# Attention and experts on one core: a joined first projection, its first heads written and read ahead, projections beside the experts one group earlier

## The chip, the cores and the metric

One core of a Trainium2 chip runs the whole program. The metric is the device time of one execution in microseconds.

## The reference

The input x is 4 batches of 1024 tokens with 128 channels. Three layers follow each other: a block of attention and experts ("ffn"), plain attention with rotary embedding, and the same block again with the same weights.

```python
def ffn(x):                                   # EPS = 1.19e-7, 16 heads of 8
    h = rms(x, n1_w)
    q, k, v = rms(heads(h @ wq.T), qn_w), rms(heads(h @ wk.T), kn_w), heads(h @ wv.T)
    ao = softmax(causal(q @ k.T * 8 ** -0.5)) @ v @ wo.T;  ao[..., :32] = 0
    x = x + ao;  xf = rms(x, n2_w)
    wts = top-2 of 4 of softmax(xf @ gate_w.T), scaled to a sum of 1
    moe = sum of wts[e] * expert_e(xf);  moe[..., :32] = 0
    return x + moe
x = x + 0.5 * ffn(layernorm(x))
x = x + attention(layernorm(x))               # 16 heads, rms on q and k, rope, no causal mask
x = x + 0.5 * ffn(layernorm(x))
```

## The kernel before

The program is written engine by engine, with semaphores set by hand. Attention runs in 12 cycles, one a layer and batch (4 of the first ffn layer, 4 of plain attention, 4 of the second ffn layer), and a cycle in 4 rounds of 4 heads. A round walks over blocks of 128 keys by 512 queries, the steps n (12 in a causal round, 16 in a full one). In a step TensorE makes scores (L571) into three pairs of PSUM banks, ScalarE takes the exponential into `probs` (L764), the diagonal blocks of causal rounds are masked by VectorE (L1098, L1101) or, for the steps in `POOL_MASKS`, by GpSimd (L1529), and TensorE multiplies by V (L548) into `O_sums`. The values of a step come four units of scores after it. At the end of a half of the queries VectorE transposes the sums (`take_sums`, L1065), before TensorE may write them again, and divides.

Queries and keys are split into three bf16 parts: upper (`HI`), middle and low. They lie with the channel on the partition in `QS`. DMAs write them as rows to HBM (`q_rows`, `k_rows`; L404) with a row of shifts (L423), and read them back for each round as 56 rows for two pairs of heads (`EQ`, `EK`; L411). All these DMAs are issued by SyncE in the order of its program.

Beside the rounds of one cycle, the projections of the next batch run as "fills": X (transposes the normalised tile), Q0 and Q1 (queries and keys, L458), V (L463), QT and KT (transposes of queries and keys, L472), each for two halves of 512 tokens (the last number). TensorE executes a fill at one of four turns of a round (`TURNS`: n = 2, 6, 9, 11 in causal rounds), VectorE drains it (`drain`). GpSimd squares (L1462), VectorE reduces (L943), ScalarE gives a first root through log and exp (L719, L726), VectorE refines it by one Newton step (`better_root`, L880 to L884), GpSimd scales (L1471) and, for plain attention, adds the rotated parts (L1486). QT and KT are split: upper part, rest, middle part by VectorE (L1004 to L1010, L977), low part by GpSimd (`low`, L1502).

Layer normalisation and the rms behind it need two scales of a row, `rstd` and `rr`, each by such a root, one after the other (`rows_1`, `rows_2`, `rows_3`).

At the start there is nothing to run beside: the first projection uses the same fills, in the order of `ALONE`, each in a bank of its own. After the attention of an ffn layer come 8 expert groups of 512 tokens (`experts`): 15 hidden products (L629), then 4 down-projections (L641), with the next group's normalisation, transposes (L607) and router among them. In the first expert layer the fills of the first batch of plain attention stand at four places of a group: `BESIDE[(group, place)]`. Their bank is one, so a fill waits until the one before is drained.

## Time and profile before

| | us |
|---|---|
| median of 3 runs | 1556.21 |
| lowest, highest | 1554.65, 1557.73 |
| the profiled execution | 1555.96 |
| its span, first to last instruction | 1553.9 |
| TensorE busy | 1439.7 (93%) |
| ScalarE busy | 1265.5 (81%) |
| VectorE busy | 796.6 (51%) |
| GpSimd busy | 317.6 (20%) |

TensorE's matmuls are pipelined, so that its busy time is an upper figure. The shares are means over stages with different limits: a start without exponentials up to 58.9, causal rounds, expert groups to 570.4, full rounds to about 1061, causal rounds and expert groups again. In rows of the profile PE is TensorE, PEld its weight load, DVE VectorE, ACT ScalarE, POOL GpSimd, SPq SyncE's queue of DMAs.

### The profile page before, as it was taken

How to read it: one execution, taken by the hardware profiler on the slowest of the kernel's cores; microseconds unless marked ns; L12 is line 12 of the kernel's file. 1: busy time of each engine (PE TensorE's matmuls, PEld its weight loads, DVE VectorE, ACT ScalarE, POOL GpSimd, SP SyncE). 2: the span in 40 equal slices, each digit the busy share in tenths (PEclk: the TensorE clock that was granted, in tenths of full speed). 3: DMA queues.
4: the chain of work that ended last, by engine and by line, in shares of the span. 5: the costliest groups of instructions: out<-in, count | busy, mean ns of one | idle time of the engine just before them, and what ended most of it. 6: DMA issues, size and time to landing. Idle time of an engine off the chain costs nothing.

```text
span 1553.9 us, 27359 instructions
## 1 busy us (share of the span) xinstructions
PE 1439.7 (93%) x10368; PEld 540.2 (35%) x10368; DVE 796.6 (51%) x2108; ACT 1265.5 (81%) x1588; POOL 317.6 (20%) x455
## 2 busy tenths in 40 slices
PE   3499999999999979999999999999999999999999
PEld 2122222225656542212222222222232222365656
DVE  5676766354566732332342252246777664455553
ACT  0499999996564539999999999999899999856564
POOL 5433433000002310320230231113333420000000
PEclk8699999999999979999999999999999999999999
DMA  4433333200000130131121121031414241000000
GB/s 143 136 90 111 97 83 110 74 21 1 1 1 1 41 90 25 48 108 25 45 92 44 45 87 49 25 106 50 132 49 138 60 138 49 1 8 14 8 14 14
DMA packets 67583, 92.11 MB, mean 59 GB/s; under 512 B 6128, under 2 KB 43248, under 8 KB 67312
## 3 DMA queue, kind: packets, MB, share of 16 engines
q1 hardware_dynamic: 67440, 90.25, 19.8%
q8 instruction: 84, 1.38, 0.4%
q14 instruction: 59, 0.48, 0.1%
HBM read 48.55 MB, written 41.68 MB: 58 GB/s over the span
## 4 chain that ended last, share of the span: by engine, by line
PE 50%; ACT 23%; issue 17%; DVE 6%; POOL 2%; DMA 1%; ACTq 0%; DVEq 0%; SPq 0%; POOLq 0%
ACT probs L764 23%; PE PS L629 16%; PE PS L548 12%; PE PS L571 7%; PE PS L641 7%; PE PS L458 3%; PE PS L463 1%; PE PS L598 1%; PE PS L613 1%; DVE oT L1065 1%; PE PS L472 1%; PE PS L453 1%; DMA q_rows<-QS 1%; PE PS L476 1%; DMA EK<-k_rows 0%
## 5 line engine op out<-in xcount | busy, mean ns | idle before, releaser
L764 ACT ACTIVATE probs<-PS 128x1024 f32<-128x1024 f32 (+2 forms) x1152 | 1021.3, 1064 | 45.2 <-PE PS L571 31.6
L548 PE MATMUL PS<-probs,V 128*9 128x512 f32 (+3 forms) x5120 | 588.8, 532 | 21.4 <-DVE oT L1065 16.8
L571 PE MATMUL PS<-EQ,EK 64*128 64x512 bf16 (+3 forms) x2560 | 392.4, 354 | 55.0 <-DMA EK<-k_rows 24.6
L571 PEld LDWEIGHTS PS<-EQ,EK 64*128 64x128 bf16 x2560 | 100.3, 93 | 552.5 <-ACT probs L764 482.9
L803 ACT ACTIVATE probs<-PS 128x512 f32<-128x512 f32 x208 | 122.1, 597 | 145.1 <-PE PS L629 144.7
L1065 DVE STREAM_TRANSPOSE oT<-PS 128x512 f32<-128x512 f32 x96 | 68.7, 715 | 237.4 <-PE PS L548 236.9
L629 PE MATMUL PS<-probs,w_ffn 128*128 128x512 f32 x320 | 148.2, 602 | 0.0
L548 PEld LDWEIGHTS PS<-probs,V 128*9 128x9 f32 x5120 | 77.2, 88 | 191.9 <-issue 140.8
L629 PE MATMUL PS<-QS,w_ffn 128*128 128x512 f32 x288 | 135.3, 596 | 0.0
L1462 POOL TENSOR_TENSOR turn_a<-nq 128x256 f32<-128x256 f32 x96 | 60.4, 659 | 360.3 <-DVE nq L989 359.6
L710 ACT ACT_TABLE_LOAD x78 | 100.1, 1283 | 27.5 <-DVE lm L1154 21.9
L641 PE MATMUL PS<-w_ffn,probs 128*128 128x96 f32 x1024 | 119.9, 275 | 0.0
L641 PEld LDWEIGHTS PS<-w_ffn,probs 128*128 128x128 f32 x1024 | 117.6, 192 | 1.6 <-issue 1.4
L1101 DVE TENSOR_TENSOR probs<-probs,seen 128x512 f32<-128x512 f32 x128 | 96.5, 754 | 15.2 <-ACT probs L764 14.9
L1529 POOL TENSOR_SCALAR_AFFINE_SELECT probs<-probs 128x512 f32<-128x512 f32 (+1 forms) x74 | 42.2, 576 | 278.1 <-ACT probs L764 278.1
L1502 POOL TENSOR_TENSOR QS<-rest,QS 128x512 bf16<-128x512 f32 x48 | 55.7, 1161 | 200.0 <-DVE QS L977 200.0
L1305 DVE SCALAR_TENSOR_TENSOR x_all<-PS,w,x_all 128x96 f32<-128x96 f32 x256 | 63.4, 310 | 63.6 <-PE PS L641 62.1
L1471 POOL TENSOR_TENSOR nq<-nq,ri 128x256 f32<-128x256 f32 x96 | 64.1, 698 | 144.5 <-DVE marked L868 144.5
L629 PEld LDWEIGHTS PS<-probs,w_ffn 128*128 128x128 f32 x320 | 60.1, 193 | 68.8 <-issue 64.2
L989 DVE COPY nq<-PS 128x512 f32<-128x512 f32 x48 | 32.9, 688 | 87.2 <-PE PS L458 87.0
L629 PEld LDWEIGHTS PS<-QS,w_ffn 128*128 128x128 f32 x288 | 52.3, 190 | 57.0 <-issue 54.8
L1098 DVE TENSOR_TENSOR probs<-probs,seen 128x512 f32<-128x512 f32 (+1 forms) x74 | 46.2, 635 | 43.0 <-ACT probs L764 43.0
(133 smaller groups left out, 1002.0 us busy)
## 6 DMA issues: line engine op xcount, KB each, us to landing
EQ<-q_rows SPq DMA_DIRECT2D x96, 224.0 KB
EK<-k_rows SPq DMA_DIRECT2D x96, 224.0 KB
q_rows<-QS SPq DMA_DIRECT2D x24, 384.0 KB, 3.1
k_rows<-QS SPq DMA_DIRECT2D x24, 384.0 KB, 2.9
q_rows<-QS SPq DMA_DIRECT2D x24, 256.0 KB, 2.3
k_rows<-QS SPq DMA_DIRECT2D x24, 256.0 KB, 2.3
q_rows<-QS SPq DMA_DIRECT2D x24, 128.0 KB, 1.7
k_rows<-QS SPq DMA_DIRECT2D x24, 128.0 KB, 1.7
```

Source lines behind the costliest of these rows:

```text
L548: ins = nc.tensor.matmul(O_sums[BLOCK * h:BLOCK * h + D + 1, off:GW], V[:, k % 2, i, HH * (r % HGS) + h, :], probs[:, slot, col:col + GW - ...
L571: ins = nc.tensor.matmul(PS[:, unit.bank + j, col:col + w], EK[rows_of, r % 2, pair, i * P:(i + 1) * P], EQ[rows_of, r % 2, pair, c * GW + ...
L629: ins = nc.tensor.matmul(PS[:, u % H_RING, :], w_ffn[:, a:a + P], rhs, start=(k == 0), stop=(k == halves - 1))
L641: ins = nc.tensor.matmul(PS[:, 3 + e % OE_RING, j * OUTC:(j + 1) * OUTC], hid[source][:, k, j * P:(j + 1) * P], wffn(f"down{e}", k, MASKED ...
L710: act.preload_act_table_set(name)
L764: nc.scalar.activation(probs[:, unit.slot:unit.slot + unit.banks, 0:unit.width], PS[:, unit.bank:unit.bank + unit.banks, 0:unit.width], AC ...
L803: nc.scalar.activation(hid[name][:, half, :], PS[:, u % H_RING, :], ACT.Silu if name == "w1" else ACT.Gelu).then_inc(s["hid_act"], 1)
L1065: v.transpose(oT[:, c, :], O_sums).then_inc(s["o_turned"], 1)
L1101: ins = v.tensor_tensor(block, block, seen[:, :].unsqueeze(1).unsqueeze(1).broadcast_to([P, 2, 2, P]), ALU.min)
L1305: ins = v.scalar_tensor_tensor(mine, PS[:, 3 + e % OE_RING, j * OUTC:(j + 1) * OUTC], w05[par][:, j, e:e + 1], mine, ALU.mult, ALU.add)
L1462: ins = nc.gpsimd.tensor_tensor(sq[:, j * 2 * C:(j + 1) * 2 * C], tile, tile, ALU.mult)
L1471: ins = nc.gpsimd.tensor_tensor(tile, tile, ri8[:, 2 * H * j:2 * H * (j + 1)].unsqueeze(2).broadcast_to([P, 2 * H, D]), ALU.mult)
```

## The change

1. The first projection is written apart (`project_first`). Both halves of 512 tokens have buffers and banks of their own, so that they follow each other without sharing. ScalarE evicts the transposes, squares, and makes upper and middle parts; VectorE reduces, scales straight from PSUM and makes the rests; GpSimd makes only the low parts. The value projections come last. The check of the gains (`over`) stands ahead of them on VectorE.
2. The parts of the first four heads (32 partitions, `AHEAD`) of batch 0 are written first, the last of them by ScalarE's queue. The first round's queries are read by SyncE and its keys by ScalarE as soon as these have landed. The other 96 partitions (`BEHIND`) are written after that, and the second round's reads wait for them.
3. GpSimd's fills of `EQ`, `EK` and `SH` go by 32-bit words, half as many elements, and all constants of GpSimd come first.
4. The two row scales of an ffn layer come from one root of 16 columns; `rows_3` is gone.
5. In causal rounds GpSimd also masks step 3; KT of half 0 goes from the first turn of round 2 to its second, V of half 1 from there to round 3 (rounds counted from 0), and the refinement of a half's root from step 4 to step 5, behind `take_sums`.
6. Beside the experts the fills begin at group 3 instead of 4, and QT and KT stand at places 2 and 3 of groups 5 and 6 instead of 0 and 1 of groups 6 and 7.

```diff
+AHEAD, BEHIND = slice(0, HH * D), slice(HH * D, P)
...
-POOL_MASKS = (0, 11)
+POOL_MASKS = (0, 3, 11)
...
-IN_MASKED_ROUNDS = (("X", 0), ("Q0", 0), ("Q1", 0), ("V", 0), ("X", 1), ("Q0", 1), ("Q1", 1), ("QT", 0), ("KT", 0), ("V", 1),
-                    ("QT", 1), ("KT", 1))
+IN_MASKED_ROUNDS = (("X", 0), ("Q0", 0), ("Q1", 0), ("V", 0), ("X", 1), ("Q0", 1), ("Q1", 1), ("QT", 0), None, ("KT", 0),
+                    ("QT", 1), ("KT", 1), ("V", 1))
...
-BESIDE = {(4, 0): "X0", (4, 1): "Q00", (4, 2): "Q10", (4, 3): "V0", (5, 0): "X1", (5, 1): "Q01", (5, 2): "Q11", (5, 3): "V1",
-          (6, 0): "QT0", (6, 1): "KT0", (7, 0): "QT1", (7, 1): "KT1"}
+
+BESIDE = {(3, 0): "X0", (3, 1): "Q00", (3, 2): "Q10", (3, 3): "V0", (4, 0): "X1", (4, 1): "Q01", (4, 2): "Q11", (4, 3): "V1",
+          (5, 2): "QT0", (5, 3): "KT0", (6, 2): "QT1", (6, 3): "KT1"}
...
+        def write(eng, k, a, w, rows_of=slice(0, P), signal=None):
+
+            eng.wait_ge(s["qs_ready"], 4 * k + 2 * a + w + 1)
...
+                eng.dma_start(of[k % 2, rows_of, lo:hi, tokens], source).then_inc(written if signal is None else signal, 16)
...
+        def read(eng, r, w):
...
+            def shifts_of(k):
                 sp.wait_ge(s["sh_ready"], k + 1)
-                if k == 0:
-                    sp.wait_ge(constant, 16 * 4)
                 shifts = q_rows[k % 2, :, SHIFT, :].rearrange("(h d) t -> h d t", d=D)
                 for part in range(2):
                     sp.dma_start(shifts[:, part, :], SH[k % 2][H * part:H * (part + 1), :]).then_inc(written, 16)
+
+
+            sp.wait_ge(constant, 16 * 4)
+            for a, w in ((0, 0), (0, 1), (1, 0)):
+                write(sp, 0, a, w, AHEAD, written_ahead)
+            shifts_of(0)
+            sp.wait_ge(written_ahead, 16 * 12)
+            sp.wait_ge(written, 16 * 2)
+            read(sp, 0, 0)
+            for a in range(2):
+                for w in range(2):
+                    write(sp, 0, a, w, BEHIND)
+            for k in range(CYCLES):
+                if k:
+                    for a in range(2):
+                        for w in range(2):
+                            write(sp, k, a, w)
+                    shifts_of(k)
                 sp.wait_ge(written, 16 * WRITES * (k + 1))
                 for r in range(HGS * k, HGS * (k + 1)):
                     if r >= 2:
                         sp.wait_ge(s["s_ready"], plan.last_unit[r - 2, len(STEPS[causal_of(r - 2)]) - 1] + 1)
-                    for w in range(2):
-                        read(r, w)
+                    if r:
+                        for w in range(2):
+                            read(sp, r, w)
...
-                if n == 0:
+                if n == 0 and k:
...
+            def project_first():
+
+                pe.wait_ge(loaded, 16 * 4)
+                for a in range(2):
+                    pe.wait_ge(first["hn"], a + 1)
+                    for j in range(G):
+                        ins = nc.tensor.transpose(PS[:, a, j * P:(j + 1) * P], first_hn[a][:, j, :], ident[:, :])
+                    ins.then_inc(first["x"], 1)
+                pe.wait_ge(consts, N_EARLY)
+                for a in range(2):
+                    pe.wait_ge(first["hnT"], a + 1)
+                    for t in range(G):
+                        ins = nc.tensor.matmul(PS[:, 2 + 2 * a + t // 2, t % 2 * 2 * C:(t % 2 + 1) * 2 * C],
+                                               first_hnT[a][:, t * P:(t + 1) * P], wffn("qkv")[:, 0:2 * C], start=True, stop=True)
+                    ins.then_inc(first["q"], 1)
+                for a in range(2):
+                    pe.wait_ge(first["scaled"], a + 1)
+                    for w in range(2):
+                        for j in range(G):
+                            ins = nc.tensor.transpose(PS[:, (6, 7, 0, 1)[2 * a + w], j * P:(j + 1) * P],
+                                                      nq[:, G * a + j, w * C:(w + 1) * C], ident[:, :])
+                        ins.then_inc(first["turned"], 1)
+                for a in range(2):
+                    for j in range(G):
+                        ins = nc.tensor.matmul(PS[:, 2 + a, j * C:(j + 1) * C], first_hnT[a][:, j * P:(j + 1) * P],
+                                               wffn("qkv")[:, 2 * C:3 * C], start=True, stop=True)
+                    ins.then_inc(first["v"], 1)
+
+            project_first()
...
+            def rows_root(k):
+                ways = 2 if LAYERS[k // B][1] else 1
+                return ("rows", k), ve[:, 0:ways, :].rearrange("p a t -> p (a t)"), ways * TB
...
+            def copy_turned(a):
+                act.wait_ge(first["x"], a + 1)
+                nc.scalar.activation(first_hnT[a], PS[:, a, :], ACT.Copy).then_inc(first["hnT"], 1)
+
+            def squares(a):
+                act.wait_ge(first["q"], a + 1)
+                nc.scalar.activation(first_sq[a].rearrange("p (b c) -> p b c", b=2), PS[:, 2 + 2 * a:4 + 2 * a, :],
+                                     ACT.Square).then_inc(first["squares"], 1)
+
+            def high(a, w):
+                act.wait_ge(first["turned"], 2 * a + w + 1)
+                if w:
+                    act.wait_ge(consts, N_EARLY)
+                bank = PS[:, (6, 7, 0, 1)[2 * a + w], :]
+                nc.scalar.activation(QS[0][:, w, HI, a * GW:(a + 1) * GW], bank, ACT.Copy,
+                                     scale=gain_k[:, :] if w else 1.0).then_inc(first["high"], 1)
+
+            def middle(a, w):
+                act.wait_ge(first["rest"], 2 * a + w + 1)
+                nc.scalar.activation(QS[0][:, w, MID, a * GW:(a + 1) * GW], rest[:, w, :], ACT.Copy).then_inc(first["middle"], 1)
+
+            copy_turned(0)
+            copy_turned(1)
+            squares(0)
+            squares(1)
             root(*half_root(0, 0))
+            high(0, 0)
             root(*half_root(0, 1))
-            root(*rows_root(1, "ve"))
-            root(*rows_root(1, "t3"))
+            high(0, 1)
+            middle(0, 0)
+            middle(0, 1)
+            high(1, 0)
+            high(1, 1)
+            middle(1, 0)
+            middle(1, 1)
+            write(act, 0, 1, 1, AHEAD, written_ahead)
+            act.wait_ge(written_ahead, 16 * 12)
+            act.wait_ge(constant, 16 * 4)
+            read(act, 0, 1)
+            root(*rows_root(1))
...
+                    step(v.tensor_scalar(ve[:, 1, :], nv, (1.0 + FFN_EPS) / C, LN_EPS * FFN_EPS, ALU.mult, ALU.add))
+                    settle()
+                v.tensor_scalar(ve[:, 0, :], nv, 1.0 / C, LN_EPS, ALU.mult, ALU.add).then_inc(s["v_ready"], 1)
...
-                        if projects and hg in (1, 2) and n == (4 if causal else 9):
+                        if projects and hg in (1, 2) and n == (5 if causal else 9):
...
+            def scale_first(a):
+
+                v.tensor_tensor(nq[:, G * a:G * (a + 1), :].rearrange("p j (h d) -> p (j h) d", d=D),
+                                PS[:, 2 + 2 * a:4 + 2 * a, :].rearrange("p b (h d) -> p (b h) d", d=D),
+                                ri8[:, :].unsqueeze(2).broadcast_to([P, P, D]), ALU.mult).then_inc(first["scaled"], 1)
+
+            def rest_first(a, w):
+                m = 2 * a + w
+                dve.wait_ge(first["high"], m + 1)
+                if m >= 2:
+                    dve.wait_ge(s["qs_ready"], m - 1)
+                bank, of_high = PS[:, (6, 7, 0, 1)[m], :], QS[0][:, w, HI, a * GW:(a + 1) * GW]
+                if w:
+                    v.scalar_tensor_tensor(rest[:, w, :], bank, gain_k[:, :], of_high, ALU.mult,
+                                           ALU.subtract).then_inc(first["rest"], 1)
+                else:
+                    v.tensor_tensor(rest[:, w, :], bank, of_high, ALU.subtract).then_inc(first["rest"], 1)
+
+            reduce_half(0, 0)
+            root_half(0, 0)
+            scale_first(0)
+            reduce_half(0, 1)
+            rest_first(0, 0)
+            root_half(0, 1)
+            scale_first(1)
+            rest_first(0, 1)
+            rest_first(1, 0)
+            rest_first(1, 1)
+            dve.wait_ge(cleared, 5)
+            for a in range(2):
+                dve.wait_ge(first["v"], a + 1)
+                v.tensor_copy(V[:, 0, G * a:G * (a + 1), :, 0:D],
+                              PS[:, 2 + a, :].rearrange("p (j h d) -> p j h d", j=G, h=H)).then_inc(first["v_used"], 1)
+            maxima(0)
...
                             low(k, 1, 1)
+                        if projects and hg == 2:
+                            low(k, 0, 0)
+                        mask(r, 3)
...
-            nc.gpsimd.memset(EQ[:, :, :, :], 0.0).then_inc(cleared, 1)
+
+            two_ones = float(np.array([0x3F803F80], np.uint32).view(np.float32)[0])
+            nc.gpsimd.memset(EQ[:, :, :, :].rearrange("p a b c -> p (a b c)").bitcast(F32), 0.0).then_inc(cleared, 1)
+            nc.gpsimd.memset(EK[:, :, :, :].rearrange("p a b c -> p (a b c)").bitcast(F32), two_ones).then_inc(cleared, 1)
             for k in range(2):
-                nc.gpsimd.memset(SH[k][:, :], 0.0).then_inc(cleared, 1)
+                nc.gpsimd.memset(SH[k][:, :].bitcast(F32), 0.0).then_inc(cleared, 1)
             nc.gpsimd.memset(V[:, :, :, :, D:D + 1], 1.0).then_inc(cleared, 1)
```

What moves, as the built programs have it. GpSimd's queue at the start before: EK, EQ, SH and V are filled, then it squares (`turn_a`), scales (`nq`), and makes low parts (`QS`).

```order
L1556 MEMSET EK 128x4096
L1557 MEMSET EQ 128x4096
L1559 MEMSET SH 32x1024 x2
L1560 MEMSET V 128x256
...
L1462 TENSOR_TENSOR turn_a<-nq 128x256 x4
L1471 TENSOR_TENSOR nq<-nq,ri 128x256 x4
L1462 TENSOR_TENSOR turn_a<-nq 128x256 x4
L1471 TENSOR_TENSOR nq<-nq,ri 128x256 x4
L1502 TENSOR_TENSOR QS<-rest,QS 128x512 x4
```

And of the change:

```order
L1678 MEMSET EQ 128x2048
L1679 MEMSET EK 128x2048
L1681 MEMSET SH 32x512 x2
L1682 MEMSET V 128x256
L1683 MEMSET later 128x128
L1684 MEMSET seen 128x128
...
L1621 TENSOR_TENSOR QS<-rest,QS 128x512 x4
L1609 TENSOR_SCALAR h_all<-x_all,rstd_hr,nmr 128x128 x8
```

The squares and scalings have left GpSimd's queue. VectorE in the third round of the first cycle before, from one transposition of sums (the second half of the round before) to the next (this round's first half):

```order
L1065 STREAM_TRANSPOSE oT<-PS 128x512
L1101 TENSOR_TENSOR probs<-probs,seen 128x4x128
L1098 TENSOR_TENSOR probs<-probs,seen 128x4x128
L1101 TENSOR_TENSOR probs<-probs,seen 128x2x256
L1004 TENSOR_SCALAR QS<-PS,gain_k 128x512
L1006 SCALAR_TENSOR_TENSOR rest<-PS,gain_k,QS 128x512
L977 CAST QS<-rest 128x512
...
L880 TENSOR_TENSOR better<-guess 128x128
L882 SCALAR_TENSOR_TENSOR better<-better,var 128x128
L884 SCALAR_TENSOR_TENSOR ri<-better,guess 128x128
L868 MEMSET marked 128x1
L1065 STREAM_TRANSPOSE oT<-PS 128x512
```

And of the change:

```order
L1161 STREAM_TRANSPOSE oT<-PS 128x512
L1197 TENSOR_TENSOR probs<-probs,seen 128x4x128
L1194 TENSOR_TENSOR probs<-probs,seen 128x4x128
L1169 RECIPROCAL rc<-oT 128x16
L1171 TENSOR_TENSOR y_all<-oT,rc 128x16x8
L1161 STREAM_TRANSPOSE oT<-PS 128x512
L963 TENSOR_TENSOR better<-guess 128x128
```

One mask, the three operations of KT and the refinement no longer stand between the two. TensorE in the expert groups before, around the start of group 6 (`nq` is transposed by QT and KT):

```order
L641 MATMUL PS<-w_ffn,probs 128x96 x16
L629 MATMUL PS<-QS,w_ffn 128x512 x4
L472 MATMUL PS<-ident,nq 128x128 x4
L629 MATMUL PS<-probs,w_ffn 128x512 x4
...
L607 MATMUL PS<-ident,QS 128x128 x4
L472 MATMUL PS<-ident,nq 128x128 x4
L641 MATMUL PS<-w_ffn,probs 128x96 x8
```

And of the change, at the end of group 5:

```order
L631 MATMUL PS<-ident,QS 128x128 x4
L665 MATMUL PS<-w_ffn,probs 128x96 x8
L653 MATMUL PS<-probs,w_ffn 128x512 x2
L637 MATMUL PS<-w_ffn,QS 128x4 x4
L496 MATMUL PS<-ident,nq 128x128 x4
L665 MATMUL PS<-w_ffn,probs 128x96 x8
L496 MATMUL PS<-ident,nq 128x128 x4
L665 MATMUL PS<-w_ffn,probs 128x96 x16
```

The two transposes of half 0 have moved from the head of group 6 to the tail of group 5, with one down-projection between them.

## Rows read from the trace of the kernel before

**Rows 1.** Windows, the start: busy us of each engine, granted clock, DMA share

```profile
0.00:58.90 58.90, 12.89 (x60) 10.27 (x62) 37.71 (x135) 4.20 (x13) 28.79 (x41) 0.75 0.55 176
```

**Rows 2.** Timeline of the start: start us, us, engine, line, operation, count

```profile
0.80 3.51 POOL L1556 MEMSET EK<- 128x4096 bf16 x1 [0.29 <-POOLq L1617]
...
6.65 1.13 DVE L896 TENSOR_SCALAR mean<-msum 128x8 f32<-128x8 f32 x1
...
12.38 1.11 DVE L935 TENSOR_SCALAR hn<-x_all,mean,hr 128x128 f32<-128x128 f32 x4
...
15.51 3.78 PE L458 MATMUL PS<-w_ffn,hnT 128*128 128x256 f32 x8 [0.78 <-DVE hnT L986]
...
42.27 1.15 POOL L1502 TENSOR_TENSOR QS<-rest,QS 128x512 bf16<-128x512 f32 x1 [0.76 <-DVE QS L977]
...
58.94 3.56 ACT L764 ACTIVATE probs<-PS 128x1024 f32<-128x1024 f32 x4 [4.32 <-PE PS L571]
```

**Rows 3.** Chain that ended last, in the start: start us, us, what

```profile
20.11 2.33 POOL turn_a L1462 x4
...
26.20 2.39 POOL nq L1471 x4
...
30.91 1.23 DVE red L943
...
51.50 6.75 DMA EK<-k_rows
```

**Rows 4.** Timeline of SyncE's queue, start: issue of DMAs

```profile
38.22 1.34 SPq L404 DMA_DIRECT2D q_rows<-QS  x3
...
47.37 0.81 SPq L423 DMA_DIRECT2D q_rows<-SH  x2
50.25 0.77 SPq L411 DMA_DIRECT2D EQ<-q_rows  x2
```

**Rows 5.** Windows, DMA share and GB/s: writing q_rows and k_rows, then reading

```profile
42.00:44.00 2.00, 0.00 (x0) 0.00 (x0) 2.00 (x10) 0.00 (x0) 1.73 (x2) 0.50 0.99 343
54.00:56.00 2.00, 0.00 (x0) 0.00 (x0) 1.25 (x8) 0.42 (x2) 0.00 (x0) 0.50 0.94 207
```

**Rows 6.** ScalarE's timeline, first cycle: in brackets the idle time before

```profile
92.47 7.93 ACT L764 ACTIVATE probs<-PS 128x1024 f32<-128x1024 f32 x9 [0.65 <-PE PS L571]
...
108.26 3.35 ACT L764 ACTIVATE probs<-PS 128x1024 f32<-128x1024 f32 x4 [1.92 <-PE PS L571]
```

**Rows 7.** Timelines of VectorE and TensorE, third round of the first cycle

```profile
101.72 0.75 DVE L1004 TENSOR_SCALAR QS<-PS,gain_k 128x512 bf16<-128x512 f32 x1
...
105.02 0.28 DVE L880 TENSOR_TENSOR better<-guess 128x128 f32<-128x128 f32 x1
...
105.99 0.71 DVE L1065 STREAM_TRANSPOSE oT<-PS 128x512 f32<-128x512 f32 x1
...
106.85 1.05 PE L548 MATMUL PS<-probs,V 128*9 128x512 f32 x8 [1.72 <-DVE oT L1065]
```

**Rows 8.** ScalarE's timeline, ninth cycle: second root of the row scales

```profile
1123.77 0.21 ACT L719 ACTIVATE log<-t 128x8 f32<-128x8 f32 x1 [1.27 <-DVE t L918]
```

**Rows 9.** TensorE's timeline, expert groups 6 and 7, and the next scores

```profile
515.57 0.63 PE L472 MATMUL PS<-ident,nq 128*128 128x128 f32 x4 [2.40 <-POOL nq L1486]
516.03 3.60 PE L629 MATMUL PS<-probs,w_ffn 128*128 128x512 f32 x8
...
546.12 1.09 PE L472 MATMUL PS<-ident,nq 128*128 128x128 f32 x4 [3.29 <-POOL nq L1486]
547.00 6.11 PE L629 MATMUL PS<-probs,w_ffn 128*128 128x512 f32 x8
...
575.32 1.46 PE L571 MATMUL PS<-EQ,EK 64*128 64x512 bf16 x6 [4.92 <-DMA EK<-k_rows]
```

**Rows 10.** Timeline, end of the expert groups: SyncE's queue and VectorE

```profile
568.93 0.77 SPq L411 DMA_DIRECT2D EQ<-q_rows  x2
...
570.44 0.99 DVE L1305 SCALAR_TENSOR_TENSOR x_all<-PS,w,x_all 128x96 f32<-128x96 f32 x4 [0.79 <-PE PS L641]
```

More of the change, by code:

```diff
@@ L80 @@
             "hid_act", "hid_dve", "oe_ready", "oe_used")
+FIRST_SEMS = ("hn", "x", "hnT", "q", "squares", "scaled", "turned", "high", "rest", "middle", "v", "v_used")
 SEMS = ("hn_ready", "t_ready", "t_free", "rows_ready", "squares_ready", "reduced", "v_ready", "log_done", "root_ready",
@@ L188, in fills_of @@
         if LAYERS[cycle // B][1]:
[L189 to L190 removed]
+            fills = {divmod(n, 4): (what[0], k, what[1]) for n, what in enumerate(IN_MASKED_ROUNDS) if what}
         else:
@@ L751, in roots_at @@
                     if n == (4 if causal else 1):
-                        return rows_root(k, "ve")
-                    if LAYERS[k // B][1] and n == (7 if causal else 9):
-                        return rows_root(k, "t3")
+                        return rows_root(k)
                 return None
@@ L1241, in work_after @@
                         rows_2(k)
-                    if two and (r, turn) == ((3, 2) if causal else (3, 3)):
-                        rows_3(k)
                     if (r, turn) == (3, 3) and LAYERS[(cycle + 1) // B][1]:
@@ L1499, in low @@
                 m = 4 * k + 2 * a + w
-                pool.wait_ge(s["split_step"], 2 * m + 2)
+                if k:
+                    pool.wait_ge(s["split_step"], 2 * (m - 4) + 2)
+                else:
+                    pool.wait_ge(first["middle"], m + 1)
                 of = QS[k % 2][:, w, :, a * GW:(a + 1) * GW]
@@ L1568, in _ @@
                                     pattern=[[1, P]], channel_multiplier=-1).then_inc(cleared, 1)
+            for a in range(2):
+                for w in range(2):
+                    low(0, a, w)
+            copy_rows(0)
             attend(0, B)
```

271 lines of the change are left out of this document (126 added, 145 removed).

## The prediction

> **What bounds the kernel now.** I read the page's 40 slices first, then the windows by stage, the chain and the timelines of the places where ScalarE stops. The span is 1553.9 us. Up to 58.9 us, before the first exponential, TensorE is busy 12.89 us and ScalarE 4.20 [rows 1]: a chain through all engines, every wait of which counts. Then 16 causal rounds (to 347), the expert groups (to 570.4), 16 full rounds (to 1061), 16 causal rounds and the expert groups again. In the rounds ScalarE's exponentials bound, with short gaps where TensorE brings scores late [rows 6]; in the groups TensorE's own matmuls bound, and it stops where they wait for a projection [rows 9].
>
> **Start.** Here nearly everything is rewritten. Before, VectorE starts normalising at 12.38 [rows 2], GpSimd squares and scales (2.33 and 2.39 us a half) [rows 3], VectorE makes both upper parts of four transposes, and GpSimd's last subtraction starts at 42.27 and ends at 43.42 [rows 2]. SyncE then waits for the stabiliser's signal (shift copies issued at 47.37), and issues the first reads at 50.25 [rows 4]. I rebuild the chain with the prices of rows:
> - One root for both row scales instead of two in series drops nine small steps (three operations, two activations, three of Newton, one product). The row of such a step shows 0.21 [rows 8]: 1.9 us. The mean took 1.13 us for 8 columns where a 128-column operation takes 0.28 [rows 2, 7]; it ended at 7.78, where the second of two fills of 3.51 us that GpSimd began at 0.80 ends [rows 2]. The fills now have half the elements; I take 1.4 us for this and its like on the next steps (bounds 0 and 2). Normalising starts at 12.4-1.9-1.4 = 9.1, and TensorE at 10.2 instead of 13.5.
> - Four transposes 1.1, ScalarE's copy 0.6, the first half's four QK matmuls. Eight records took 3.78 us at mostly the lower clock [rows 2], a matmul being two records: 3.8. So half 0 is there at 15.7 and half 1, at the higher clock, at about 17.6.
> - ScalarE squares from PSUM, 1024 wide, 0.9 us (four activations of that width in 3.56) [rows 2]. Bounds for this unseen form: 0.6, half a reduction of that width [rows 3], and 1.5, twice VectorE's 512 columns [rows 7]. VectorE reduces and makes the variance in 1.5 (1.23 the reduction) [rows 3]: 18.2. The second squares stand ahead of the root on ScalarE and end at 18.6; log and exp 0.7, Newton 1.0 (105.02 to 105.99) [rows 7], scale from PSUM 1.4 (twice the 0.75 of 512 columns) [rows 7]: 21.8. GpSimd's 2.33, its wait and 2.39 are gone.
> - Half 1 queues behind it on VectorE: reduction 1.5 to 23.3, log and exp 24.0, Newton 25.0, scale 26.5, transposes 27.2. Then upper part 0.6 twice on ScalarE, rest 0.75, middle part 0.6, GpSimd's 1.15 [rows 2]: the last of four is ready at 31.7 against 43.42.
> - The value projections now come behind, and SyncE gets the stabiliser's signal at about 32, since the check of the gains was moved ahead; it waits for nothing longer. ScalarE issues the last three ahead-writes in 1.3 us (as SyncE did) [rows 4]; landing takes another 2.1 (47.37+0.81 to 50.25) [rows 4]: 35.1 against 50.25.
> - From first read issued to first score took 8.0 us here (50.25 to 51.50+6.75) [rows 3, 4], but 6.4 at the second attention (568.93 to 575.32) [rows 9, 10]. Now Q and K are issued by two queues and the second round's reads are not behind them: 6.4, so scores at 41.5 and the first exponential at 42.3 against 58.94 [rows 2].
>
> **Gain at the start 16.6 us** (bounds 12, with the unseen forms dear and 8.0 for the reads, and 19). Hidden work: constants, statistics of the other rows, row scales of batch 1 and normalising, some 10 us of VectorE from 31.6, end at 42, before TensorE wants them in the first round; without that cover, each late us costs one.
>
> The Trainium skill ("DMA: Bandwidth & Descriptors", section "Issuing engines are not separate DMA queues") says that DMAs issued by ScalarE and SyncE run on the same 16 engines and interleave, so that a second issuer saves only the issue time. No row of before shows two issuers. It speaks against the last step, and by it the reads would cost up to 3 us more: the K read on ScalarE's queue may share with the 96-partition writes behind SyncE's Q read. That is the first rival below.
>
> **Causal rounds.** In each of the six cycles that project beside them (three a layer) one gap of 1.92 stands in the third round [rows 6]. TensorE waits 1.72 us for the transposition of the sums [rows 7], because VectorE is late: ahead of it stand the third head mask, K's upper and middle part (0.75+0.75+0.43) and the root's refinement, which starts at 105.02 and ends as the transposition starts at 105.99 [rows 7]. The change puts the mask on GpSimd, K one place later, the root behind the transposition: 0.7+1.9+1.0 = 3.6 us earlier, more than 1.72. V moves to the fourth round, where it had no fill; a fill in the crowded place of round two costs ScalarE 0.65 [rows 6], and I charge 0.3 for it (bounds 0 and 0.65). 6 x (1.92-0.3) = 9.7 us (bounds 6 and 12). ScalarE is the bound of the round, so each of its gaps is on the path.
>
> **Row scales in the cycles.** Six cycles lose a root of two small activations, about 0.1 us each of ScalarE's time between exponentials: 1.2. One waited 1.27 for its input and is gone [rows 8]. The added operation makes the first root 0.2 later in four cycles. 1.2+1.3-0.8 = 1.7 us (0 to 4).
>
> **Expert groups.** Projections for the second attention move one group ahead, and Q, K half 0 from places 0 and 1 of group 6 to places 2 and 3 of group 5. TensorE's waits of 2.40 and 3.29 us for GpSimd's rotation disappear: nearly a whole group then lies between the rotation and the transpose. After the second wait the clock was at the lower level, eight records taking 6.11 against 3.60 [rows 9]: 2.5 more. Together 8.2. Given back: Q and K now lie one down-projection apart in the same bank. K's fill waits until VectorE has drained Q (two operations of about 0.75, after the logits) [rows 7], which I put at 0.8 us each, twice; and half 1's scale on GpSimd now stands behind the low part of K (1.15 and 2.39) [rows 2, 3], so VectorE's rotation, then the next group's outputs, come about 0.6 to 1 late. 8.2-2.4 = 5.8, say 6 (2 to 9).
>
> **Second attention's start.** The last down-projection ends at 570.40 and the first score runs at 575.32, 4.92 later, for the reads issued at 568.93 [rows 9, 10]. With the projections done a group earlier these land 20 us before. Next in line are the experts' sums, the last from 570.44 to 571.43 [rows 10], needed only by the third unit. Scores start at 570.6: 4.7, and 0.3 for the clock that no longer falls: 5 us (3 to 6.5).
>
> **Sum.** 16.6+9.7+1.7+6+5 = 39. The profiled execution took 1555.96 (span 1553.9 and 2.06 around it), the median of the runs is 1556.21, so the two agree. 1555.96-39 = 1517.
>
> **Rivals.**
> 1. The postponed writes bite. 96 partitions are 2.4 MB, 7 us at 343 GB/s, and the first reads 0.9 MB, 4.4 us at 207 [rows 5]. If K's read is interleaved with them it lands up to 3 us later. The second round's reads must wait for all of them: begun at 36, all is written at about 49.5 (7+4.4, and 2.1 to land) and read by 56 to 57.5, wanted at 59. A slip of 5 us in either stalls. Against it: SyncE's Q read is ahead of the writes on its queue, and their issue takes 6 us. Gives 1520 to 1524. Chance 0.13.
> 2. VectorE becomes the bound of the groups: K's wait and the late rotation repeat in groups 4 to 6 and eat the 6 us. Against: VectorE has a free stretch early in each group. 1523. Chance 0.09.
> 3. Slower. Mask 3 waits on GpSimd's queue in all 32 causal rounds, ahead of it the low parts of Q and K (1.15) [rows 2], which wait for VectorE. It decides from 1.3 us of ScalarE's idle a round: 32 x 1.3 = 42, more than the 39 gained; at 1.5 the time is 1517+48 = 1565. Against: the value products of that step come four units, about 3.7 us, after its exponential, and only two rounds of four have a low part there. The skill ("SBUF — State Buffer") describes the port pair that GpSimd and VectorE share as an exclusive lock; by that, moving a mask frees VectorE of less than its length; the mean that ended with GpSimd's fill agrees [rows 2]. Chance 0.03.
> 4. The change doesn't do what it says, since the first round waits for something else (a table load, the constants): within 0.2% of before. 0.01.
>
> Forecast as summed: 0.74.
>
> **Numbers.** 0.2% of the time, 3.1 us, is about what a measurement can tell from no change. Faster 0.96, same 0.01, slower 0.03. The bounds added would give 1505 to 1533; independent errors of 3.5, 3, 2, 3.5 and 1.5 make about 6, and the two first rivals lie above: 1507 to 1527.
>
> **What would show it.** First exponential at 42 (41 to 46). No wait of TensorE for the second round's K. Gap of 1.92 gone from the third rounds, none over 0.7 in the fourth. No wait of TensorE for the rotation in the groups, short ones before K's transposes. First exponential of the second attention within 1 us of the last down-projection. Wrong would be: exponentials before 40 or after 47, or a stall of several us 17 us behind the first.

## The result and the profile after

The changed kernel took 1521.74 us, median of 4 runs (1520.78 to 1522.86), against 1555.73 for the kernel before in runs beside it (1554.65 to 1557.73): ratio 0.978, 95% interval [0.9763, 0.9797]. The forecast was 1517 with a range of 1507 to 1527. The profiled execution took 1520.78, its span is 1519.1 against 1553.9: 34.8 us less, where the sum was 39.

Windows by stage of the profile after, to be held against [rows 1]. Columns: stretch, its length, busy time of each engine, granted clock (1.00 is the upper level), share of the DMA engines, GB/s.

```profile
core 0: us, PE busy (x) PEld busy (x) DVE busy (x) ACT busy (x) POOL busy (x), PEclk, DMA share, GB/s
0.00:42.10 42.10, 14.31 (x60) 11.91 (x62) 27.25 (x109) 11.04 (x21) 14.55 (x25) 0.78 0.60 190
42.10:328.60 286.50, 272.74 (x2491) 76.52 (x2487) 164.67 (x353) 272.05 (x339) 92.12 (x137) 0.99 0.32 89
328.60:544.60 216.00, 212.29 (x1016) 137.16 (x1012) 132.11 (x456) 120.59 (x179) 27.43 (x36) 1.00 0.09 24
```

| term | forecast | by stage boundaries of the two traces |
|---|---|---|
| start | 16.6 | 58.94 to 42.11: 16.8 |
| causal rounds and row scales | 9.7 + 1.7 | 288.70 to 286.50, 285.10 to 281.80: 5.5 |
| expert groups | 6 | 222.8 to 216.0: 6.8 |
| second attention's start | 5 | 5.6 to 0.6 between the last down-projection and the exponential: 5.0 |

One term missed, by half. The four rows sum to 34.1 of the 34.8; the full rounds, which no row holds, took 485.6 before and 484.9 after.

**Start.** The timeline, for [rows 2 to 4]; columns: start, duration, engine, line, operation, tiles, shapes, count, idle time ahead and what ended it.

```profile
8.86 1.11 DVE L1478 TENSOR_SCALAR hn<-x_all,mean,rstd_hr 128x128 f32<-128x128 f32 x4
...
14.77 1.02 ACT L883 ACTIVATE turn_a<-PS 128x1024 f32<-128x1024 f32 x1 [1.96 <-PE PS L716]
...
19.07 1.22 DVE L1505 TENSOR_TENSOR nq<-PS,ri 128x1024 f32<-128x1024 f32 x1
...
28.28 2.27 POOL L1621 TENSOR_TENSOR QS<-rest,QS 128x512 bf16<-128x512 f32 x2 [0.79 <-ACT QS L896]
...
35.00 1.66 SPq L369 DMA_DIRECT2D EQ<-q_rows  x2
35.00 1.66 ACTq L369 DMA_DIRECT2D EK<-k_rows  x2
...
40.76 2.21 SPq L362 DMA_DIRECT2D q_rows<-QS  x3
...
41.47 1.46 PE L595 MATMUL PS<-EQ,EK 64*128 64x512 bf16 x8 [11.09 <-DMA EK<-k_rows]
...
42.11 1.02 ACT L811 ACTIVATE probs<-PS 128x1024 f32<-128x1024 f32 x1 [4.89 <-PE PS L595]
```

Normalising begins at 8.86 (forecast 9.1), the last low part ends at 30.55 (31.7), the reads are issued at 35.00 (35.1), the scores run 6.47 later (6.4). The postponed writes were issued beside the reads, up to 45, and between 43 and 75, where the second round starts, TensorE waits for no landing.

**Third and fourth causal round.** ScalarE's gaps, for [rows 6]. The first row, from the kernel before, is a small gap behind the 1.92. The others are of the kernel after: the 0.65 of round two, then two new ones.

```profile
111.78 10.42 ACT L764 ACTIVATE probs<-PS 128x1024 f32<-128x1024 f32 x12 [0.18 <-PE PS L571]
```

```profile
75.92 7.93 ACT L811 ACTIVATE probs<-PS 128x1024 f32<-128x1024 f32 x9 [0.65 <-PE PS L595]
...
94.01 8.42 ACT L811 ACTIVATE probs<-PS 128x1024 f32<-128x1024 f32 x10 [0.98 <-PE PS L595]
...
103.06 1.94 ACT L811 ACTIVATE probs<-PS 128x1024 f32<-128x1024 f32 x2 [0.64 <-PE PS L595]
```

The 1.92 and the 0.18 are gone, but 0.98 and 0.64 stand in their place in all six cycles. Behind the 0.98, VectorE's timeline and the waiting value product:

```profile
88.50 0.69 DVE L1197 TENSOR_TENSOR probs<-probs,seen 128x512 f32<-128x512 f32 x1
...
89.75 0.74 DVE L1100 TENSOR_SCALAR QS<-PS,gain_k 128x512 bf16<-128x512 f32 x1
90.53 0.75 DVE L1102 SCALAR_TENSOR_TENSOR rest<-PS,gain_k,QS 128x512 f32<-128x512 f32 x1
91.31 0.47 DVE L1073 CAST QS<-rest 128x512 bf16<-128x512 f32 x1
91.70 0.68 DVE L1197 TENSOR_TENSOR probs<-probs,seen 128x512 f32<-128x512 f32 x1
...
92.44 0.62 PE L572 MATMUL PS<-probs,V 128*9 128x256 f32 x8 [0.98 <-DVE probs L1197]
```

K's three parts now lie between the masks of steps 5 and 7, so the second mask, not the transposition, is late.

**Groups and second attention**, for [rows 9, 10]. TensorE's timeline, with ScalarE's first exponential as its last row; the last down-projection ends at 544.6, just ahead of the scores.

```profile
488.12 0.66 PE L496 MATMUL PS<-ident,nq 128*128 128x128 f32 x4 [0.48 <-DVE rest L1106]
...
502.19 1.13 PE L622 MATMUL PS<-w_ffn,yT 128*128 128x96 f32 x8 [1.26 <-DVE yT L1178]
...
516.83 0.66 PE L496 MATMUL PS<-ident,nq 128*128 128x128 f32 x4 [0.48 <-DVE rest L1106]
...
544.71 0.61 PE L595 MATMUL PS<-EQ,EK 64*128 64x512 bf16 x4
...
545.19 1.02 ACT L811 ACTIVATE probs<-PS 128x1024 f32<-128x1024 f32 x1 [3.81 <-PE PS L665]
```

The waits of 2.40 and 3.29 for the rotation are gone and the clock stays at its upper level. K's fills wait 0.48 twice (forecast 0.8), the outputs of the next group 1.26 (0.6 to 1). One more wait for VectorE, 1.46 in group 4, stood at the same place of group 5 before.

### The profile page after: what moved, and what is told of

Same layout as the page of the kernel before. It is cut to its first block, busy times and chain, and to the rows that moved or that the text cites. A ratio compares the mean times of both kernels' runs of the same rounds, so it can differ in the third digit from the quotient of the medians.

```text
span 1519.1 us, 27267 instructions
## 1 busy us (share of the span) xinstructions
PE 1436.0 (95%) x10368; PEld 541.1 (36%) x10368; DVE 756.3 (50%) x2014; ACT 1270.0 (84%) x1584; POOL 323.1 (21%) x471
## 4 chain that ended last, share of the span: by engine, by line
PE 32%; ACT 19%; issue 13%; DVE 2%; ACTq 0%; POOL 0%; POOLq 0%; DVEq 0%
ACT probs L811 19%; PE PS L653 10%; PE PS L572 7%; PE PS L595 5%; PE PS L665 5%; PE PS L482 2%; PE PS L487 1%; PE PS L500 1%; PE PS L622 0%; PE PS L637 0%; PE PS L496 0%; DVE QS L1104 0%; DVE rest L1106 0%; ACT guess L778 0%; PE PS L477 0%
## 5 line engine op out<-in xcount | busy, mean ns | idle before, releaser
L1646 POOL TENSOR_SCALAR_AFFINE_SELECT probs<-probs 128x512 f32<-128x512 f32 (+1 forms) x106 | 63.2, 600 | 301.6 <-ACT probs L811 301.6
L1577 POOL TENSOR_TENSOR turn_a<-nq 128x256 f32<-128x256 f32 x88 | 55.6, 661 | 327.2 <-DVE nq L1085 326.5
L1586 POOL TENSOR_TENSOR nq<-nq,ri 128x256 f32<-128x256 f32 x88 | 60.9, 721 | 141.0 <-DVE marked L951 141.0
L1197 DVE TENSOR_TENSOR probs<-probs,seen 128x512 f32<-128x512 f32 x96 | 72.7, 757 | 16.3 <-ACT probs L811 15.8
```

The source lines that it names most:

```text
L1197: ins = v.tensor_tensor(block, block, seen[:, :].unsqueeze(1).unsqueeze(1).broadcast_to([P, 2, 2, P]), ALU.min)
L1586: ins = nc.gpsimd.tensor_tensor(tile, tile, ri8[:, 2 * H * j:2 * H * (j + 1)].unsqueeze(2).broadcast_to([P, 2 * H, D]), ALU.mult)
L1646: ins = nc.gpsimd.affine_select(out=block, in_=block, compare_op=ALU.is_ge, fill=0.0, base=0, pattern=[*([0, some] for some in block.shape ...
```

## Experiments

Each kernel is the changed one with the edit shown. "Gaps" are those of ScalarE over 0.3; "low part" is the place of GpSimd's low part of K's half 0, ahead of its scaling of half 1 or behind it. "Cycle" is the time from the 0.65 gap of the first round to the same gap one cycle on, in the first causal layer (57.58 to 129.44 in the profile after). It repeats within 0.1 us from cycle to cycle, while the medians of the kernel before differ between sets of runs by up to 1.9 us (1555.12 to 1557.03), so the cycle decides where two times lie close. The start varies too: in the profiles of the ten other kernels below that share the start of the changed one, the first exponential came at 42.5 to 43.3, once at 44.4, and at 42.1 in that of the changed one.

| kernel | K, V places | mask 3 on | root | low part | gaps, third and fourth round | cycle | time |
|---|---|---|---|---|---|---|---|
| before | old | VectorE | ahead | ahead | 1.92, none | 72.75 | 1555.73 |
| after | new | GpSimd | behind | behind | 0.98, 0.64 | 71.86 | 1521.74 |
| c_pool011 | new | VectorE | behind | behind | 0.97, 0.64 | 71.97 | 1522.30 |
| c_mask7 | new | GpSimd | behind | behind | 0.36, 0.64 | 71.24 | 1518.38 |
| c_v33 | K new, V last | GpSimd | behind | behind | 0.97, none | 71.52 | 1520.96 |
| c_oldplaces | old | GpSimd | behind | behind | none | 70.73 | 1516.34 |
| r_rootonly | old | VectorE | behind | behind | 0.45, none | 71.11 | 1518.46 |
| r_maskonly | old | GpSimd | ahead | behind | 0.35, none | 70.94 | 1517.31 |
| r_lowfirst | old | GpSimd | ahead | ahead | 1.25, none | 71.83 | 1522.42 |

### Which of the two new gaps costs what

c_mask7:

```
+ if early and n == 6: mask(r, 7)     # third round of a projecting cycle
  if turn is not None: work(cycle, hg, turn)
```

> The changed kernel, with one edit: in the third causal round of the six cycles that project, VectorE makes the mask of step 7 before it drains K's half 0 (turn at step 6) instead of behind it. Theory A (the 0.98 us gap of ScalarE in the third round is VectorE's order: TensorE's value product waits 0.98 us for that mask, behind 0.74+0.75+0.47 of K's parts): the gap shrinks, to nothing or to the 0.65 that the first two rounds show at the same place, so 0.3 to 0.98 us six times: 2 to 6 us faster than the changed kernel, 1516 to 1520 us. Rival B (TensorE is full in the second half of a round, fills included, and the wait only stands where its work would be short anyway): the gap stays within 0.1 of 0.98 or moves to the next unit; 1521 to 1522 us. Rival C (K's parts come later, GpSimd's low part and with it the writes and the next round slip): slower, 1523 or more.

1518.38 (1517.79 to 1518.66), ratio 0.9758 [0.9744, 0.9771]: 3.4 us under the changed kernel. The gap fell from 0.98 to 0.36 in every cycle, 6 x 0.62 = 3.7. Theory A holds, and no new gap over 0.3 stands behind it.

c_v33:

```
+ if not B <= cycle - 1 < 2 * B:      # where the last place is free
+     fills[divmod(LAST_PLACE, 4)] = fills.pop((3, 0))      # LAST_PLACE = 15
```

> The changed kernel, with one edit: V's second projection goes from the first place of the fourth causal round to its last (behind step 11) in the five cycles where that place is free. Theory A (what a fill costs goes by where in the round it stands: behind step 2 four V matmuls of 1.16 us in all starve ScalarE for 0.64, behind step 11 V's first half shows no gap in the first round): 5 x 0.64 = 3.2 us faster than the changed kernel, about 1518.5. Rival B (a fill of 1.16 us costs ScalarE the same wherever it stands in a round, as TensorE has no slack): the 0.64 turns up behind step 11 or at the start of the next cycle; 1521.5 to 1522.

1520.96 (1519.9 to 1521.61), ratio 0.9773 [0.976, 0.9786]. The 0.64 is gone and nothing stands behind step 11, yet the cycle is only 0.34 shorter and the time 0.8. The rest stands in the first round of the next cycle, where the changed kernel has no gap:

```profile
122.20 5.18 ACT L814 ACTIVATE probs<-PS 128x1024 f32<-128x1024 f32 x6 [0.28 <-PE PS L598]
```

0.64 less 0.28 is 0.36 a cycle. So both theories had a part of it: the place sets the price, as A says, and of the 0.64 some 0.28 turns up at the start of the next cycle, as B says.

c_pool011:

```
- POOL_MASKS = (0, 3, 11)
+ POOL_MASKS = (0, 11)
...
- mask(r, 3)                          # in GpSimd's program
+ if (r, 3) in plan.masked_by_pool:
+     mask(r, 3)
```

> The changed kernel with head mask 3 back on VectorE (masks 0 and 11 alone on GpSimd, as before). Theory A (VectorE's queue at the start of the third round sets the gap there, and the mask took 0.7 us of it): in the third rounds VectorE is 0.7 us later at every point, TensorE's wait for step 7's mask or for the transposition grows by up to 0.7, six times: 2 to 4 us slower than the changed kernel, 1524 to 1526. Rival B (mask 3 was never on the path once the root stands behind the transposition): 1521 to 1522. Rival C (GpSimd's masks cost VectorE time on their shared port in all 32 rounds): faster than the changed kernel, 1519 or less.

1522.3 (1521.72 to 1523.24), ratio 0.9783 [0.977, 0.9797]; cycle 0.11 longer. Rival B: with the new places, moving the mask is worth 0.1 us a cycle (with the old ones 0.38, r_rootonly against c_oldplaces). A's 2 to 4 us missed, and so did C: taking the mask off GpSimd gave VectorE nothing that shows in the time.

c_oldplaces:

```
- ("QT", 0), None, ("KT", 0), ("QT", 1), ("KT", 1), ("V", 1))
+ ("QT", 0), ("KT", 0), ("V", 1), ("QT", 1), ("KT", 1))
```

> The changed kernel with the fills in the old places: K half 0 at the first place of the third round, V's second half at its second place, the fourth round without a fill; mask 3 on GpSimd and the root behind the transposition stay. Theory A (the two new gaps of 0.98 and 0.64 come from the new places, and the old 1.92 was mask, K's parts and root together, 0.7+1.0 of which are gone without moving K): the 0.64 goes, the third round's gap is 0.2 to 1.0; 0 to 6 us faster than the changed kernel. Rival B (moving K and V was what removed the wait of 1.92): third rounds show 1 to 1.9 us again and the time is 1 to 5 us above the changed kernel, 1523 to 1527.

1516.34 (1514.84 to 1516.62), ratio 0.9743 [0.973, 0.9756]: 5.4 us faster than the changed kernel, its third and fourth rounds without a gap over 0.3. So moving K and V was not what removed the 1.92; it made the 0.98 and the 0.64.

### What the 1.92 was

r_rootonly: the old places, the mask on VectorE; r_maskonly: the old places, `root_half` at step 4 again instead of 5.

> The changed kernel with the causal rounds as before in all but one thing: fills in the old places, head mask 3 on VectorE, and only the root's refinement behind the transposition of the sums. Theory A (the 1.92 us gap was made by the root's refinement alone standing ahead of the transposition, 0.97 us plus its wait for the exponential of the root): the third rounds show no gap over 0.3; a cycle of 70.7 to 70.9 us, and 1516 to 1517.5 us, as with the old places and the mask on GpSimd (1516.34). Rival B (it takes both root and mask): a gap of 0.3 to 0.9 in the third rounds, 1518 to 1522 us.

> The changed kernel with fills in the old places and the root's refinement ahead of the transposition, as before; head mask 3 on GpSimd. Theory A (the root's place makes the gap, the mask hardly counts): the third rounds show 1.2 to 1.9 us of gap, a cycle 72 to 72.4 us, 1524 to 1528 us. Rival B (any 0.7 us taken off VectorE's queue ahead of the transposition is gained one for one, and the mask alone brings most of it): a gap under 1.2, 1520 to 1523 us.

1518.46 (1517.46 to 1519.31), ratio 0.9759 [0.9745, 0.9774], and 1517.31 (1516.75 to 1517.69), ratio 0.9753 [0.9739, 0.9767]. Either edit alone, with the low part behind, brings most of what both bring. My theory that the root's place alone makes the gap fell for r_maskonly: I expected 1.2 to 1.9, and 0.35 stood there. A mask of 0.69 had removed 1.57. VectorE's and GpSimd's timelines of the kernel before and of r_maskonly show the other part:

```profile
103.79 1.16 POOL L1502 TENSOR_TENSOR QS<-rest,QS 128x512 bf16<-128x512 f32 x1 [3.88 <-DVE QS L977]
103.91 1.19 DVE L1075 TENSOR_TENSOR y_all<-oT,rc 128x128 f32<-128x128 f32 x1
```

```profile
87.93 0.29 DVE L1171 TENSOR_TENSOR y_all<-oT,rc 128x128 f32<-128x128 f32 x1
```

The product of the shares took 1.19 beside GpSimd's low part of K, and 0.29 without it. The change put that low part behind the scaling of half 1, and so out of the way: an edit that my prediction passed over. r_lowfirst puts it back:

```
- scale(k, 1); low(k, 0, 1); low(k, 1, 0)
+ low(k, 0, 1); scale(k, 1); low(k, 1, 0)
  mask(r, 11)
```

> The kernel of the run with the old fill places, mask 3 on GpSimd and the root ahead of the transposition (1517.31 us, third rounds' gap 0.35, cycle 70.94), with GpSimd's low part of K's half 0 put ahead of its scaling of half 1 again, as before the change. Before, that low part ran from 103.79 to 104.95, and VectorE's product of the shares beside it took 1.19 us where it takes 0.29 elsewhere. Theory A (the 1.92 us gap was mask 3, 0.7, and a 0.9 us stretch of VectorE by that low part; moving the low part behind the scaling removed the second): VectorE's product takes 1.1 to 1.2 us again, the gap is 1.0 to 1.3, a cycle 71.6 to 72.0 us, 1521.5 to 1523.5 us. Rival B (the mask alone carried it, since it also waits for the exponentials of its step): gap within 0.2 of 0.35, 1517 to 1518 us.

1522.42 (1521.03 to 1522.78), ratio 0.9779 [0.9765, 0.9793]: 5.1 slower than r_maskonly, gap 1.25, cycle 71.83. GpSimd and VectorE in the third round:

```profile
87.91 1.16 POOL L1621 TENSOR_TENSOR QS<-rest,QS 128x512 bf16<-128x512 f32 x1 [1.33 <-DVE QS L1073]
88.02 1.20 DVE L1171 TENSOR_TENSOR y_all<-oT,rc 128x128 f32<-128x128 f32 x1
```

The product starts 0.11 behind GpSimd's operation and ends 0.15 behind it. So, taken off in this order, the 1.92 was 0.67 of mask (1.92 to 1.25), 0.90 of the low part's place (1.25 to 0.35) and 0.35 of root. In another order the shares differ: taken off last, the mask is worth 0.45 (r_rootonly). The low part alone, with mask and root as before, was not run.

The Trainium skill ("SBUF — State Buffer", section "Who interferes with whom") says that a VectorE instruction with two inputs in SBUF contends with a GpSimd instruction that reads SBUF, and that the contention is an exclusive lock. This pair of runs agrees, 0.29 against 1.20.

### Places within a round

t_turn4, on c_oldplaces: `TURNS[True]` from (2, 6, 9, 11) to (2, 4, 9, 11).

> The changed kernel with the old fill places (1516.34 us), and the second fill of each causal round behind step 4 instead of step 6. Theory A (what a fill costs ScalarE goes by its place: steps 5 to 9 are narrow, TensorE is behind there without a break from step 6 to step 9, and the 0.65 gap of the first two rounds is the backlog of two fills of 1.13 us in that stretch): the 0.65 shrinks to 0.2 or less in both rounds, up to 2 x 0.5 x 6 = 6 us faster, 1510 to 1514 us. Rival B (a round's gap is the sum of TensorE's work over ScalarE's in it, wherever the fills stand): 1516 to 1517 us. Rival C (V's drain of 0.7 us now stands ahead of the transposition in the third round, and an X drain just ahead of Q's fill): new gaps of 0.3 to 0.7 in the third rounds, 1517 to 1520 us.

1537.27 (1536.9 to 1537.58), ratio 0.9875 [0.9859, 0.9891]: 21 us slower, all three theories far off. ScalarE, first two rounds:

```profile
52.31 0.60 ACT L811 ACTIVATE probs<-PS 128x512 f32<-128x512 f32 x1 [0.56 <-PE PS L595]
53.40 6.09 ACT L811 ACTIVATE probs<-PS 128x1024 f32<-128x1024 f32 x7 [0.49 <-PE PS L595]
60.03 2.85 ACT L811 ACTIVATE probs<-PS 128x1024 f32<-128x1024 f32 x3 [0.54 <-PE PS L595]
```

New gaps in every round, around the narrow step 5 (its exponential takes 0.60), and most of the old one stays: a cycle of 74.06 against 70.73. Two waits of TensorE come with the new place. In the third round it waits 0.76 for VectorE to drain K before V's fill can have the bank. And in the first three rounds it waits 0.39 for the transposition of the sums (128.68, 73.42 and 92.88): in the old place the fill ran while VectorE transposed and covered that. How much of the 21 us is the narrow step's and how much is these waits' isn't separated. That place counts (A's premise) is shown; which way it works I had wrong.

### Start

s_noahead:

```
- write(sp, 0, a, w, AHEAD, written_ahead)
+ write(sp, 0, a, w)                  # all 128 partitions, nothing BEHIND
...
- act.wait_ge(written_ahead, 16 * 12)
+ act.wait_ge(written, 16 * WRITES)   # both first reads wait for all writes
```

> The changed kernel, but batch 0's heads are written for all 128 partitions before the first reads, by the same two queues; nothing is postponed. Theory A (writing 32 partitions ahead takes some 2.4 MB out of the way of the first reads, 7 us at the 343 GB/s seen, part of which lay beside the projection anyway): first reads issued 3 to 7 us later than 35.0, but landing 1 to 2 sooner as nothing runs beside them; first exponential at 44 to 48; 1524 to 1527 us. Rival B (the postponed writes beside the reads cost as much as they save): first exponential within 1 us of 42.1, 1521 to 1523 us.

1524.62 (1523.74 to 1525.26), ratio 0.9801 [0.9787, 0.9815]: 2.9 slower. Issues of the reads and the first scores:

```profile
37.31 2.05 SPq L369 DMA_DIRECT2D EQ<-q_rows  x4
37.31 1.15 ACTq L369 DMA_DIRECT2D EK<-k_rows  x2
...
44.41 1.46 PE L591 MATMUL PS<-EQ,EK 64*128 64x512 bf16 x8 [14.37 <-DMA EK<-k_rows]
```

The reads start 2.3 later and then take 7.10, with the second round's reads and not writes beside them. The changed kernel's own profile has 6.47, but the ten other kernels with its start took 6.9 to 7.5 from the first issue to the scores. So the split is worth 2 to 3 us of the 16.8, all of it in the earlier issue. What the postponed writes cost the reads beside them is not shown: no run has the reads alone.

s_konsp: `read(act, 0, 1)` out, `read(sp, 0, 1)` behind `read(sp, 0, 0)`.

> The changed kernel, with the first read of K issued by SyncE behind that of Q instead of by ScalarE beside it; the postponed writes stand behind both. Theory A (two issuers slow each other, 1.66 us for two transfers against 0.77 alone, and K's read shares the engines with the postponed writes): issue of both within 1.6 to 2 us, the scores start within 0.7 us of before the edit, perhaps sooner; 1520.5 to 1522.5 us. Rival B (two queues are worth the issue time of one, and the K read comes 0.8 to 1.6 us later): first exponential at 43 to 44, 1522.5 to 1523.5 us.

1522.18 (1520.33 to 1522.65), ratio 0.9783 [0.9768, 0.9797]: 0.4 slower, less than these runs can tell. The time is A's; the first exponential, at 43.34, is B's, but it lies where the kernels that keep both queues have theirs (42.5 to 44.4). SyncE issued Q and K in 1.27 and 0.84, one after the other, where the two queues took 1.66 each at once: 0.45 between the ends. From the first issue to the scores it took 7.02, no more than with two queues. So no worth of the second queue is seen.

### Towards a faster kernel

g_spaced, on c_oldplaces: the transposes of Q's halves at place 1 of groups 5 and 6, and `scale(B, 1)` ahead of `low(B, 0, 0)`.

> The changed kernel with the old fill places (1516.34 us), and in expert groups 5 and 6 the transposition of Q's half at place 1 instead of 2, and GpSimd's scaling of half 1 ahead of the low parts of half 0. Theory A (K's fill waited 0.48 us twice for VectorE to drain Q in the same bank, and the next group's outputs came 1.26 late because the rotation stood behind the low part of K): the two waits of 0.48 and the one of 1.26 go, 1.5 to 2.2 us faster, 1514.1 to 1514.9 us. Rival B (VectorE is then late elsewhere in the same group, the drain of Q in front of an expert's sum, or the rotation itself being the late one): half or less comes, 1515.3 to 1516.5 us.

1513.41 (1512.99 to 1514.85), ratio 0.9726 [0.9712, 0.974]: 2.9 faster than c_oldplaces by the medians, but only 1.3 of it lies in the stage: in the profiles it took 215.3 from the first hidden product to the first exponential, against 216.6. The waits of 0.48, 0.48 and 1.26 are gone; group 5 shows a new one of 1.45, as group 4 had already. The two edits were not run apart. GpSimd, VectorE and TensorE in group 4:

```profile
446.21 2.38 POOL L1586 TENSOR_TENSOR nq<-nq,ri 128x256 f32<-128x256 f32 x4 [17.27 <-DVE marked L951]
446.34 0.52 DVE L963 TENSOR_TENSOR better<-guess 128x4 f32<-128x4 f32 x1 [0.20 <-ACT guess L778]
...
446.90 0.55 DVE L965 SCALAR_TENSOR_TENSOR better<-better,msx 128x4 f32<-128x4 f32 x1
447.48 0.55 DVE L969 SCALAR_TENSOR_TENSOR rx<-better,guess 128x4 f32<-128x4 f32 x1
448.06 1.08 DVE L1225 TENSOR_TENSOR QS<-h_all,rx 128x512 f32<-128x512 f32 x1
...
449.20 0.66 PE L631 MATMUL PS<-ident,QS 128*128 128x128 f32 x4 [1.45 <-DVE QS L1225]
```

g_swapped, on g_spaced:

```
- root(*half_root(B, g - 4)); root(("x", k, g + 1), fn["msx"], G)
+ root(("x", k, g + 1), fn["msx"], G); root(*half_root(B, g - 4))
```

and the same order on VectorE (`normed` ahead of `root_half`, the half's variance behind `residual`).

> The kernel with the old fill places and the spaced groups (1513.41 us), and in expert groups 4 and 5 the root of the router's norm ahead of that of the projection's half, on ScalarE and on VectorE (the variance of the half is made behind the router's, its sum of squares stays where it was). There TensorE waits 1.45 us in each of the two groups for VectorE's normalised tokens, which end at 449.14: VectorE first refines the half's root, ScalarE's exponential for the tokens waits 1.68 us for that, and then GpSimd's scaling runs beside VectorE (0.52, 0.55, 0.55 us for three steps that take 0.16 alone, 1.08 for 0.69). Theory A (order and port, both removed since the half's root, and with it GpSimd's start, come behind the tokens): both waits go, 2.5 to 2.9 us faster, 1510.5 to 1511 us. Rival B (the half's root comes 1 to 2 us later and delays the scaling, the rotation and the next outputs, where VectorE is late again): half or less, 1512 to 1513.5 us.

1511.68 (1510.28 to 1512.42), ratio 0.9711 [0.9695, 0.9727]. Both waits are gone; its groups up to the first exponential took 212.2 against 215.3 in the profiles. The medians differ by 1.7, and so do the two profiled times, since the first round took 1.4 longer in this one (the first cycle's mark stands at 59.23 against 57.86); why it did is open. The time lies between the two theories, whose cause A named. It is 10 us faster than the changed kernel.

## Why the prediction was right, and where it wasn't

- **Start, 16.6: measured 16.8.** Some prices were wrong and cancelled: squares took 1.02 (0.9), the scale 1.22 (1.4), the low part was done 1.1 early, its gain used up by 4.45 from there to the reads' issue (3.4 forecast). From the mean to the first normalising it took 2.26 (6.60 to 8.86) against 5.73 (6.65 to 12.38) [rows 2], 3.5 less where 3.3 was forecast. GpSimd's fills end at 5.76 now, ahead of the mean, which takes 0.22 where it took 1.13 [rows 2]. The close hit on the reads, 6.47 for 6.4, was luck of the one profile: in those of the other kernels with this start they took 6.9 to 7.5, and the first exponential stood 0.4 us or more later.
- **Causal rounds, 9.7 (with row scales 11.4): measured 5.5. This step failed.** By the gaps the rounds gave 6 x (1.92+0.18-0.98-0.64) = 2.9. The sentence "0.7+1.9+1.0 = 3.6 us earlier, more than 1.72" added three moves to beat one wait. The 1.9 of K was not removed but carried to the masks of steps 5 and 7 (0.98, of which c_mask7 gave back 0.62), and V was charged 0.3 from a crowded place, when its own price at step 2 was 0.64, at the bound I had named. The other 0.9 that really left VectorE's path, GpSimd's low part, wasn't in the sum. In the old places the other edits gave a cycle of 70.73, 2.02 under before.
- **Row scales, 1.7: too small.** Of the six roots that went, four stood in the causal rounds and two in the full ones (at 924.22 and 1044.28 in the profile before). Over the causal stretches ScalarE's busy time fell by 0.8 in each layer (272.86 to 272.05, 268.33 to 267.49), and where the wait of 1.27 stood there is one of 0.41 now: 2.5 together. The full rounds lost the other two, and are 0.7 shorter. With the 2.9 of the gaps, and 0.3 lost in a first round that waits 1.31 for its scores where it waited 1.03, this makes 5.1 of the 5.5; 0.4 stays unassigned.
- **Groups, 6: measured 6.8.** K's waits were 0.48 instead of 0.8, the outputs 1.26 late instead of 0.6 to 1, which together is 2.2 given back instead of 2.4. TensorE's busy time in the stage fell by 3.1 (215.41 to 212.29), where the clock's term was 2.5.
- **Second attention, 5: measured 5.0.**
- **Rivals.** The postponed writes did not bite where the rival saw the stall: TensorE waits for no data at the second round. VectorE did not eat the 6 us, though all four waits left in the groups (1.46, 0.48, 1.26, 0.48) are for it. Mask 3 costs no wait on GpSimd that shows: c_oldplaces, with it there, is faster than r_rootonly, without. The lock of the port pair, weighed in that rival for the mask alone, worked at another place.

## What to carry to other kernels

When several edits remove one wait, they don't add up: take the smallest that does it, and see where each moved piece of work now stands and who is queued behind it. Read an operation's duration in the very place where it is on the path (1.19 against 0.29 for the same product): the excess is a price of its neighbour on the other engine, and reordering that neighbour can be worth more than shortening the queue. A fill beside a bound loop is priced by its place in the loop, not by its length alone.
